# A two-layer graph network on one core: the halves of the first step's attention moved apart in TensorE's order, and the second step's row normalisation moved to GpSimd

### What does this kernel compute?

```python
h = relu(layernorm(x));  x = x + A @ (h @ W + b) / deg[:, None]        # 3327 nodes, 256 features
X = relu(layernorm(x))                                                 # layer 2, then:
S = S + eye(n);  Rf = S / S.sum(1)[:, None];  Rb = S / S.sum(0)[:, None]
Xf = Xb = Xa = X;  Z = 0
for s in range(2):                                                     # two steps
    logits = (Xa @ W1) @ W2 @ (Xa @ W3).T
    A = softmax over the largest entries of each row that reach 0.9 of its softmax mass, others 0
    Xf, Xb, Xa = Rf @ Xf, Rb @ Xb, A @ Xa
    Z = Z + (Xf @ U1[s] + Xb @ U2[s] + Xa @ U3[s])
Y = X + Z
return x + (Y - mean(Y)) / sqrt(var(Y) + 1e-5) * gamma + beta
```

### What does the change do?

- **First step, TensorE.** `attend` is split into a call for each half. The high half of tile t + 1 is multiplied after the query and key of tile t and ahead of its products; the low half comes after the transposes of the diffused tile, and the two late logit chunks are issued inside it, ahead of its 19th of 26 tiles.
- **Second step, the result.** The product with the identity goes, but for the last tile. ScalarE copies the products out, GpSimd adds the stored result (`add_result`), and ScalarE takes sum, mean and squares one tile later (`added_result`), now between its second count and its copies of the turned tile. GpSimd's `normalise_result` does mean, 1/sqrt, gamma and beta for every tile but the last.
- **Second step, the row maximum.** VectorE only reduces (`highest`), after it has copied the bracket; ScalarE makes the two biases from the maximum. GpSimd's `first_bracket` takes up the first count before the second is there (`offer`).
- **The end.** VectorE adds x in five pieces, each with its own store. The last tile's products go into `lg[0]`, those of the two diffused parts before the attended part has been turned.

```diff
 LO_CHUNK = HALF // 2
...
 TEAMS = [(k, min(TEAM, NT - k)) for k in range(0, NT, TEAM)]
...
-                sp.wait_ge(y_done[1], t + 1)
+                sp.wait_ge(y_added, t + 1)
...
-            for half, (t0, t1) in enumerate(((HALVES[0]), (HALVES[1][0], NT - 1))):
-                sp.wait_ge(y_norm, half + 1)
+            for k, (t0, t1) in enumerate(PIECES):
+                sp.wait_ge(y_norm, k + 1)
                 sp.dma_start(out[t0 * P:t1 * P, :].rearrange("(t p) d -> p t d", p=P), y_all[:, t0:t1, :]).then_inc(out_done, DMA)
...
             def first_bracket(t, m, b):
-                pool.wait_ge(expo_ready[1], t + 1)
...
+                ends, whole, minus_slack = lead[:, b, 8:12], found[:, b, 4:5], aims[:, 0:1]
+
+                def offer(r):
+                    place = scalar_points[:, 2 * r:2 * r + 1]
...
+
+                pool.wait_ge(first_counted, t + 1)
+                G.tensor_tensor(minus_slack, ends_t[:, 0:1], found[:, b, 6:7], ALU.subtract)
...
+                G.tensor_tensor(ends, ends, ends_c[:, :], ALU.add)
+                offer(0)
+                pool.wait_ge(expo_ready[1], t + 1)
+                offer(1)
...
-            def centre_result(t, m, b):
+            def add_result(t, m, b):
+                y = tile3(y_all, tile_of(m, b))
+                pool.wait_ge(y_out[1], t + 2)
+                pool.wait_ge(y_loaded[1], DMA * (t + 1))
+                G.tensor_tensor(y, y, y_in[:, :], ALU.add).then_inc(y_added, 1)
+
+            def normalise_result(t, m, b):
+                y, column = tile3(y_all, tile_of(m, b)), bass.ds(tile_of(m, b), 1)
                 pool.wait_ge(y_moments, t + 1)
-                y = tile3(y_all, tile_of(m, b))
-                G.tensor_tensor(y, y, mean[:, bass.ds(tile_of(m, b), 1)].broadcast_to([P, D]), ALU.add)
+                G.tensor_tensor(y, y, mean[:, column].broadcast_to([P, D]), ALU.add)
+                G.tensor_tensor(rstd[:, column], var[:, column], share, ALU.mult)
                 pool.drain()
-                G.tensor_tensor(y, y, gamma_sb, ALU.mult).then_inc(y_centred, 1)
+                G.tensor_tensor(rstd[:, column], rstd[:, column], least_var, ALU.add)
+                pool.drain()
+                G.tensor_tensor(rstd[:, column], rstd[:, column], minus_half, ALU.pow)
+                pool.drain()
+                G.tensor_tensor(y, y, rstd[:, column].broadcast_to([P, D]), ALU.mult)
+                pool.drain()
+                G.tensor_tensor(y, y, gamma_sb, ALU.mult)
+                pool.drain()
+                G.tensor_tensor(y, y, beta_sb, ALU.add).then_inc(y_centred, 1)
 
             for b in range(2):
                 first_bracket(b, 0, b)
             pool.wait_ge(gamma_in, DMA * 2)
-            with pool.Fori(0, NT // 2 - 1) as i:
-                for b in range(2):
-                    first_bracket(i * 2 + b + 2, i + 1, b)
-                    centre_result(i * 2 + b, i, b)
-            centre_result(NT - 2, NT // 2 - 1, 0)
+
+            def results(t, m, b):
+                if not (isinstance(t, int) and t >= NT - 2):
+                    first_bracket(t + 2, m + 1, b)
+                if not (isinstance(t, int) and t == 0):
+                    normalise_result(t - 1, m - 1 + b, 1 - b)
+                if not is_last(t):
+                    add_result(t, m, b)
+            skewed_loop(pool, results)
...
                 def exponentials(t, b):
 
                     act.wait_ge(logits_copied[s], t + 1)
+                    if s == 1:
+                        for j in range(2):
+                            A.activation(below_max_all[:, b, j:j + 1], tops[:, b:b + 1], ACT.Identity, scale=-1.0, bias=offsets[:, j:j + 1])
+                        act.drain()
                     A.activation(expo[b][:, 0:N], expo[b][:, 0:N], ACT.Exp, bias=neg_max[b],
...
+                    if s == 1:
+                        last.then_inc((first_counted, expo_ready[1])[r], 1)
...
+                def result_moments(m, b):
+                    y, column = tile3(y_all, tile_of(m, b)), bass.ds(tile_of(m, b), 1)
+                    act.drain()
+                    A.activation(mean[:, column], y_sum[:, :], ACT.Copy, scale=-1.0 / D)
+                    act.drain()
+                    A.activation(flat(xt[:, :, :]), y, ACT.Square, bias=mean[:, column], accum_out=var[:, column]).then_inc(y_moments, 1)
+
+                def added_result(t, m, b):
+                    A.activation(flat(xt[:, :, :]), tile3(y_all, tile_of(m, b)), ACT.Copy, accum_out=y_sum[:, :])
+                    result_moments(m, b)
+
                 def step(t, m, b):
                     more = not (isinstance(t, int) and t >= NT - 2)
-
+                    before = None if isinstance(t, int) and t == 0 else (t - 1, m - 1 + b, 1 - b)
+
+                    if is_last(t):
+                        act.wait_ge(fb_turned[1], t + 2)
+                        A.activation(flat(xfbt[:, :, :]), flip_ps[1][:, :], ACT.Copy).then_inc(last_turned, 1)
                     for g, (k0, n) in enumerate(P_GROUPS):
                         act.wait_ge(p_flipped, t * NG + g + 2)
                         A.activation(probs_t[:, k0 * P:(k0 + n) * P], flip_ps[g % 2][:, 0:n * P], ACT.Copy).then_inc(p_moved, 1)
 
                     if is_last(t):
-                        act.wait_ge(var_ready, 1)
-                        A.activation(rstd[:, 0:NT - 1], rstd[:, 0:NT - 1], ACT.Sqrt).then_inc(std_ready, 1)
+                        act.wait_ge(y_added, t + 1)
+                        added_result(*before)
+                        A.activation(y_sum[:, :], least_var, ACT.Sqrt)
                     if more:
                         exponentials(t + 2, b)
                         refine(b, 0)
 
                     act.wait_ge(pv_done[1], t + 1)
                     A.activation(ht[b][:, :], pv_ps[:, 0:D], ACT.Copy, scale=kept_inv[b]).then_inc(xa_ready[1], 1)
+                    if before is not None and not is_last(t):
+                        act.wait_ge(y_added, t + 1)
                     if more:
                         refine(b, 1)
+                    if before is not None and not is_last(t):
+                        added_result(*before)
                     act.drain()
-                    act.wait_ge(fb_turned[1], t + 2)
+                    if not is_last(t):
+                        act.wait_ge(fb_turned[1], t + 2)
                     act.wait_ge(x_turned[1], t + 1)
-                    A.activation(flat(xfbt[:, :, :]), flip_ps[1][:, :], ACT.Copy)
+                    if not is_last(t):
+                        A.activation(flat(xfbt[:, :, :]), flip_ps[1][:, :], ACT.Copy)
                     A.activation(flat(xt[:, :, :]), pv_ps[:, D:2 * D], ACT.Copy).then_inc(x_t_ready[1], 1)
                     if not is_last(t):
                         diffused(t + 1, m + b, 1 - b)
                     act.wait_ge(y_done[1], t + 2)
-                    y, column = tile3(y_all, tile_of(m, b)), bass.ds(tile_of(m, b), 1)
-                    A.activation(y, pv_ps[:, 0:D], ACT.Copy, accum_out=y_sum[:, :]).then_inc(y_out[1], 1)
-                    act.drain()
-                    A.activation(mean[:, column], y_sum[:, :], ACT.Copy, scale=-1.0 / D)
-                    act.drain()
-                    A.activation(turned[:, 0:D], y, ACT.Square, bias=mean[:, column], accum_out=var[:, column]).then_inc(y_moments, 1)
+                    y = tile3(y_all, tile_of(m, b))
+                    if is_last(t):
+                        A.activation(y, lg[0][:, 0:D], ACT.Copy, accum_out=y_sum[:, :]).then_inc(y_out[1], 1)
+                        result_moments(m, b)
+                    else:
+                        A.activation(y, pv_ps[:, 0:D], ACT.Copy).then_inc(y_out[1], 1)
                 for t in range(2):
                     exponentials(t, t)
                     for r in range(EVALS_SCALAR[s]):
...
                 else:
-                    tiles_loop(act, step)
-            act.wait_ge(var_ready, 2)
+                    skewed_loop(act, step)
+            act.wait_ge(var_ready, 1)
...
-                def attend(t):
-                    pe.wait_ge(xa_ready[0], t + 2)
-                    for p, (turned_p, ready) in enumerate(((turned_hi, hi_turned), (turned_lo, lo_turned))):
-                        if is_last(t):
-                            next_logits(((0, 1), (2,))[p])
-                        pe.wait_ge(ready, t * DMA + 2 * DMA)
-                        for k in range(NT):
-                            for part in range(2):
-                                last = T.matmul(kept_ps[0][:, 0:D], turned_p[:, k, :], parts[:, k, part * D:(part + 1) * D],
-                                                start=(p == 0 and k == 0 and part == 0),
-                                                stop=(p == 1 and k == NT - 1 and part == 1))
-                    last.then_inc(pv_done[0], 1)
+                def attend(t, p, late=None):
+                    if p == 0:
```

(146 more changed lines are left out.)

### What did one profiled run look like?

How to read it: one execution, slowest core, us unless ns; L and a number is a source line. 1 busy time by engine, 2 the same in 40 slices (tenths; PEclk the granted TensorE clock), 3 DMA queues, 4 the chain that set the end, 5 groups by cost and what they waited for, 6 DMA issues and landing times.

```text
span 1997.6 us, 37487 instructions
## 1 busy us (share of the span) xinstructions
PE 1777.0 (89%) x11660; PEld 1312.2 (66%) x11660; DVE 1634.1 (82%) x3964; ACT 1364.9 (68%) x2201; POOL 605.1 (30%) x1056
## 2 busy tenths in 40 slices
PE   4999964899999999993976699999999999999997
PEld 3888832677777777773763466666666676767665
DVE  5444467899999999998864899999999999999987
ACT  5222266888888888983835568686868686777752
POOL 4000131244444444441341132324242323232330
PEclk9999976899999999997988899999999999999998
DMA  6999721454444444442433010101010101010122
GB/s 170 196 202 203 195 100 56 97 117 117 112 105 116 106 111 114 110 108 56 112 77 125 22 42 21 42 21 42 21 42 21 42 21 42 21 41 22 38 91 72
DMA packets 235345, 168.26 MB, mean 84 GB/s; under 512 B 188451, under 2 KB 220577, under 8 KB 235168
## 3 DMA queue, kind: packets, MB, share of 16 engines
q1 hardware_dynamic: 221264, 117.44, 21.6%
q0 software_dynamic: 3744, 22.14, 7.2%
q10 hardware_dynamic: 10288, 28.12, 4.2%
HBM read 107.99 MB, written 37.49 MB: 73 GB/s over the span
## 4 chain that ended last, share of the span: by engine, by line
issue 35%; DVE 21%; PE 19%; POOLq 9%; DVEq 7%; POOL 4%; DMA 2%; ACT 2%; ACTq 0%
DVE probs_t L1588 7%; DVE stats L1595 5%; POOLq L720 5%; PE lg L1165 2%; DMA probs_t<-row_scalars 2%; PE bank L1096 2%; PE bank L1095 2%; PE bank L1079 2%; PE lg L1096 2%; PE lg L1095 2%; PE bank L1200 2%; DVEq L1783 1%; DVE sorted_e L1614 1%; PE bank L1052 1%; DVEq L1612 1%
## 5 line engine op out<-in xcount | busy, mean ns | idle before, releaser
L1188 PE MATMUL bank<-both,s_tile 128*128 128x512 f16 x1352 | 302.4, 381 | 16.9 <-issue 16.9
L1257 PE MATMUL bank<-xcur,probs_t 128*128 128x256 f32 x1352 | 296.1, 379 | 0.0
L1165 PE MATMUL lg<-k_t,q_tile 64*128 64x512 f32 (+1 forms) x820 | 191.6, 568 | 96.1 <-DVE expo L1485 89.1
L1257 PEld LDWEIGHTS bank<-xcur,probs_t 128*128 128x128 f32 x1352 | 255.0, 190 | 33.6
L1188 PEld LDWEIGHTS bank<-both,s_tile 128*128 128x128 bf16 x1352 | 132.8, 98 | 166.7 <-issue 20.0
L1485 DVE TENSOR_SCALAR_CACHE_REDUCE expo<-lg 128x1024 f32 (+1 forms) x208 | 206.8, 1023 | 43.1 <-PE lg L1165 27.4
L660 POOL TENSOR_TENSOR window<-window,probs_t 128x832 f16<-128x832 f32 x104 | 215.2, 2069 | 81.1 <-ACT probs_t L937 68.6
L1165 PEld LDWEIGHTS lg<-k_t,q_tile 64*128 64x128 f32 x820 | 69.3, 192 | 178.6 <-DVE expo L1485 123.1
L868 ACT ACTIVATE expo<-expo,below_max 128x3327 f32<-128x3327 f32 x52 | 159.4, 3065 | 24.7 <-DVE below_max L1493 23.7
L699 POOL TENSOR_TENSOR aims<-found 128x2 f32<-128x2 f32 x26 | 5.1, 195 | 555.6 <-ACT found L903 555.6
L1588 DVE SCALAR_TENSOR_TENSOR probs_t<-expo,mine 128x1664 f32 (+3 forms) x54 | 156.4, 2896 | 8.4 <-issue 8.0
(11 more groups left out here) (303 smaller groups left out, 3628.6 us busy)
## 6 DMA issues: line engine op xcount, KB each, us to landing
s_tile<-s_scratch SPq DMA_DIRECT2D x28, 832.0 KB, 4.5
expo<-in_adj POOLq DMA_DIRECT2D x25, 831.8 KB, 9.7
s_tile<-s_scratch ACTq DMA_DIRECT2D x24, 832.0 KB, 4.5
s_scratch<-s_tile SPq DMA_DIRECT2D x14, 832.0 KB, 10.1
s_scratch<-probs_t SPq DMA_DIRECT2D x6, 832.0 KB, 9.3
s_scratch<-window SPq DMA_DIRECT2D x6, 832.0 KB, 9.6
q_tile<-q_scratch SPq DMA_DIRECT2D x104, 32.0 KB, 2.1
xa_scratch<-ht ACTq DMA_DIRECT2D x26, 128.0 KB, 2.2
```

What stands on the lines that cost most here:

```text
L1165: last = T.matmul(lg[c % 2][:, h * CHUNK:h * CHUNK + w], q_tile[b][DA * h:DA * (h + 1), :], k_all[DA * h:DA * (h + 1), s, c0:c0 + w], star ...
L1188: last = T.matmul(s_ps[:, 0:width], s_tile[b][:, k, :], moving, start=(k == 0 and part == 0), stop=(k == NT - 1 and part == 1))
L1257: last = T.matmul(kept_ps[1][:, 0:D], probs_t[:, k * P:(k + 1) * P], xcur[:, k, :], start=(k == 0), stop=(k == NT - 1))
```

### How long did it take before?

| what | value |
|---|---|
| median of 3 | 2000.2 us (1999.85 to 2000.92) |
| the profiled execution: its time, its span | 1999.62 us, 1997.6 us |
| PE (TensorE) busy | 1777.0 us, 89% |
| DVE (VectorE) busy | 1634.1 us, 82% |
| ACT (ScalarE) busy | 1364.9 us, 68% |
| POOL (GpSimd) busy | 605.1 us, 30% |
| mean granted TensorE clock | 0.961 of full speed |

### What was expected?

VectorE was taken to bound both steps, with TensorE in slack. 2000.2 us less 8 (row maximum), plus 6 (GpSimd's interference), less 3 (the end) gave 1995 us, range 1981 to 2009 us.

### Did it help?

New time over old: 0.9967, so close to no change.

The changed kernel takes 1993.57 us (median of 7, 1992.67 to 1995.62) against 2000.2 us (median of 7) for the kernel before, timed beside it: a ratio of 0.9967, 95% interval 0.9958 to 0.9977, or 6.6 us less. The profiled executions have spans of 1990.9 and 1997.6 us, so they carry the same difference, 6.7 us.

The account below looks back on a forecast made before the run.

Parts of the forecast that it names:

- The row maximum: Second step: taking the bias subtraction, 0.16 us, and 0.17 us of issue off VectorE's path saves 0.33 x 25 = 8 us.
- the meetings with GpSimd: Second step: GpSimd's added passes lengthen one VectorE operation by 0.36 us, most likely once per tile; about 6 us come back.
- half the time hidden: Second step: the 0.36 us that VectorE loses beside GpSimd per tile costs nothing half the time, leaving about 6 us.
- The count of the passes: Second step: GpSimd gets four more passes over 128x256 per tile.
- The product with the identity: Second step: its removal comes off TensorE's slack, not off VectorE's path; no gain counted.
- The first step: TensorE's new order acts on an engine that waits 1.07 us for VectorE; about 0, at most 7 us gained.
- The end: Last tile's chain loses the first copy, 0.60 us, identity product, 0.70 us, and ten of twelve products, 2.2 us; some 3 us.
- The stores of the other tiles: At the end: they had already finished before the last store, so no gain was counted.
- The way to slower: Second step: GpSimd meets VectorE two or three times per tile, 27 us against 11 saved; 2016 or about 2008 us; slower 0.24.

### Why was the prediction right, and which of its terms were not?

- **The sum.** The forecast was 1995 us, faster; measured were 1993.57 us. The direction held, and so did its ground, that VectorE paces the middle tiles of both steps. That the number came so near is in part luck. The row maximum gave nearly 12 us over 22 tiles (8 us forecast), the meetings with GpSimd (operations of VectorE that take longer beside GpSimd's passes) took back about 9 us (6 us forecast), and two effects at the start of the second step that were not in the sum, 3.3 us lost and about 2.6 us gained, nearly cancel.
- **The main cause.** The gain of the second step is the row maximum taken off VectorE's path. Put into the kernel before by itself, this move brought the time to 1991.4 us, 9 us less, which is more than the whole change gives (6.6 us). The forecast had 0.33 us per tile, from the subtraction of 0.16 us and the 0.17 us before it. It is 0.53 us: the reduction also no longer has its own 0.17 us of waiting behind the last logit copy, as the copy of the bracket stands there now, and the wait behind that copy serves both. Before, 4.73 us passed from `kept_inv` (VectorE's last operation for a tile) to the reduction and 0.82 us from there to the first pass over the whole row; in a tile of the changed kernel without a meeting 4.56 us pass to the copy and 0.46 us from there.
- **What takes it back.** The forecast said that GpSimd's new passes would meet VectorE once per tile at 0.36 us, half of it hidden, for 6 us in all (0.24 us per tile). By its own terms that is 0.36 x 25 / 2 = 4.5 us. The mechanism is shown, the size was too low: the stretches from `kept_inv` to the first long pass and from there to the second are 0.22 and 0.17 us longer than without meetings, 0.39 us per tile or 8.6 us over 22 tiles. With two of GpSimd's five passes over 128x256 left out, the kernel took 1984.0 us and its period fell from 33.69 to 33.30 us. The step that failed is "half the time hidden". In 17 of 26 tiles the copy of the bracket was longer, 0.54 us in the median of these and 0.57 us at most instead of 0.17 us, and in 16 of the 17 the long pass behind it as well (3.76 to 3.90 instead of 3.69 us); in 6 more tiles it was the operation behind the long pass. The count of the passes was off too: GpSimd has five over 128x256 per tile where it had two, so three more and not four, and three operations over 128x1.
- **The product with the identity.** The forecast put it on TensorE's slack and gave it nothing. In the kernel before with only the move of the row maximum, which still has this product, the waits of TensorE's multiplications for `kept_inv` fell from 6.1 us over 22 tiles to none. So the slack just held at that period; the removal gave room, not time.
- **The first step.** "About 0" is what came out, but not for the reason given: the first `kept_inv` of the second step came 0.8 us later. The period is 0.06 us longer under the new order (26.02 against 25.96 us, and 25.96 us with the old order put back), 1.5 us over 25 tiles; where that comes from is not shown. Otherwise the argument that TensorE only waits elsewhere holds for the tiles in the middle. It overlooked the last tile, where nothing of VectorE's is left to wait for and TensorE itself is the path: its low half now comes behind 3.35 us of products and transposes of the tile before. Putting the old order back in the changed kernel brought the start of the second step from 1120.00 to 1116.70 us and the time to 1991.5 us. Against these 3.3 us stands the early half of the bracket, which the forecast did not price. GpSimd takes up ScalarE's second count at the same time in the kernel before and in the changed kernel with the old order (1082.72 and 1082.68 us), and has the bracket ready at 1090.17 and at 1087.54 us, 2.6 us earlier. The early half was not run by itself.
- **The end.** 3 us were forecast (its terms are 0.60, 0.70 and 2.2 us, 3.5 us in sum), 2.9 us measured, with a part that the forecast did not have. The products and the identity product that no longer follow ScalarE's copy are 1.7 us, not 2.9 us: with them put behind the copy again, the end came 31.6 us after the last `kept_inv` instead of 29.9 us. The forecast took ten of twelve products off the chain; it is eight, as the last four need the attended part. 0.8 us come from transposes at a higher clock, and 0.4 us go with the shorter copy. The stores of the other tiles gave nothing, as forecast: from the last operation on VectorE to the end it was 7.8 us and is 7.7 us.
- **The way to slower.** Three meetings per tile, for 2016 us, did not come: no tile has all three places longer, and where two are, they cost 0.27 to 0.55 us together and not 0.36 us each.

GpSimd pays far more for a meeting than VectorE. In the changed kernel its addition over 128x1 took 3.46 us beside VectorE's pass over 3327 columns, and 0.19 us in a tile where no such pass was under way (at 1390.10 us):

```profile
1419.95 3.68 DVE L1742 SCALAR_TENSOR_TENSOR window<-window,row_powers,expo 128x3327 f32<-128x3327 f32 x1
1420.21 3.46 POOL L742 TENSOR_TENSOR lead<-span,lead 128x1 f32<-128x1 f32 x1
```

The Trainium skill, page "SBUF — State Buffer", section "Who interferes with whom", says that the port pair which the two share is an exclusive lock, and that a VectorE instruction with two SBUF inputs contends with a GpSimd instruction that reads SBUF. The trace agrees: the GpSimd operation of 3.46 us ends at 1423.67 us, as VectorE's pass does (1419.95 + 3.68 = 1423.63 us).

### What carries over to other kernels?

When an engine paces a loop without waiting, take single small operations with their waits off it; here one such move of 0.53 us per tile was worth more (9 us) than the whole change (6.6 us). Work that is moved to GpSimd is not free for VectorE: look at where GpSimd's last pass ends against VectorE's next operations, small ones too (here a copy over 128x16 went from 0.17 to 0.54 us and one over 128x1 with two inputs from 0.16 to 0.52 us), and count the meetings per tile from there. A new order inside a loop has to be priced at the last tile as well, where the engine that had slack becomes the path.

### What did the runs show that was not expected?

TensorE's granted clock at the end was not the same in all kernels. Before, TensorE stood idle for 1.83 us ahead of the last transposes, and the granted clock in the 5.1 us that followed was 0.67 in the mean, between its two levels of 1.2 and 2.4 GHz: 1.00 up to 1966.60 us, then 0.50 from 1967.00 to 1970.00 us. In the kernel before with only the move of the row maximum it stood idle for 2.47 us and got 0.67 too, from 1956.50 to 1961.70 us. In the changed kernel the four transposes of the diffused tile fill part of the wait, it is idle for 1.21 us, and the clock stays at 1.00; the same transposes go through 0.8 us sooner. The changed kernel with the last tile's products put behind ScalarE's copy has that filling too and also kept 1.00 (1.23 us idle). The Trainium skill, page "TensorE: Matmul & The Clock Gate", section "What's actually happening", says that K, the share of the clock that is granted, is binary; the trace agrees, with 1.00 and 0.50 in the two parts of the stretch. Whether the filling or the shorter wait is what keeps the clock up was not tested.

The last store, of 127 rows, is the longest single item behind the last product: it moves 24 GB/s in the view of the DMA, where the stores of the other tiles moved about 350 GB/s, and no part of the change touches it.
